# Score operands stacked piece by piece from separate buffers, with grouped row maxima, in an eight-core transformer kernel

## The diff under test

q's pieces get six buffers of their own: four in the space of `v_flat` and two in `diag_w2`, so k's copies no longer overwrite what q's copies read, and the copies of each piece wait for that piece alone. k's copies wait for k's pieces, and no longer for q's copies to land. The setting of v's ones and of its tail moves behind the landing of q's copies. The first of the butterfly loads now waits until all of k's copies have landed. Score parts of one tile of queries that are 128 or 256 wide share a PSUM bank over four or two heads, and one reduction takes their maxima; a group of four heads has 38 reductions in place of 48, in 10 loop steps in place of 12. The first scores start at step 13 in place of 15, the four butterfly products move from steps 10 to 16 to steps 8 to 14, and the turns of the butterfly weights start at step 52 in place of 56.

```diff
--- before.py
+++ after.py
@@ -76,8 +76,9 @@
     PER_CHUNK = 8
     CHUNKS = len(BLOCKS) // PER_CHUNK
 
-    SPARTS = [(h, q, a, min(a + HALF, (q + 1) * P)) for h in range(H) for q in range(NT)
-              for a in range(0, (q + 1) * P, HALF)]
+    SPARTS = [(h, HALF // (z - a), q, a, z) for g in range(H // HG) for q in range(NT)
+              for a, z in [(a, min(a + HALF, (q + 1) * P)) for a in range(0, (q + 1) * P, HALF)]
+              for h in range(g * HG, (g + 1) * HG, HALF // (z - a))]
 
 
     half_ends = [n // PER_CHUNK for n, (h, q, k) in enumerate(BLOCKS) if k == q and q % 4 == 3 and h % HG == HG - 1]
@@ -85,12 +86,12 @@
     unit_starts = [0] + [end + 1 for end in half_ends[:-1]]
 
     MAXES, LAG = len(SPARTS) * HG // H, 2
-    MAX_PER_STEP, LEAD = 4, 15
-    MAX_STEPS = MAXES // MAX_PER_STEP
+    MAX_PER_STEP, LEAD = 4, 13
+    MAX_STEPS = -(-MAXES // MAX_PER_STEP)
     STEPS = LEAD + CHUNKS + LAG + 1
-    UP_TURNS = H // HG * (MAX_STEPS + 2)
-
-    V_STEP, V_BANKS, UP_STEPS = 0, (4, 5), (10, 12, 14, 16)
+    UP_TURNS = H // HG * (MAX_STEPS + 2) + 4
+
+    V_STEP, V_BANKS, UP_STEPS = 0, (4, 5), (8, 10, 12, 14)
     MADE, SSM_LOADS = 8, 9
 
     J_PE = J - 6
@@ -268,12 +269,17 @@
         v_aug = v_flat[:, 0:V_COLS].rearrange("p (i h d) -> p i h d", i=NT, h=H)
         P_AT, P_RING = 16384 + V_COLS + 16, 4
 
-        rope_e, rope_r, qk_rest, pieces = [], [], [], []
+        rope_e, rope_r, qk_rest = [], [], []
         for at in (8192, P_AT):
             rope_e.append(part(at, T))
             rope_r.append(part(at + T, T))
             qk_rest.append(part(at + 2 * T, 2 * T).rearrange("p (e t) -> p e t", e=2))
-            pieces.append(part(at + 4 * T, PIECES * 2 * T, BF16).rearrange("p (n e t) -> p n e t", n=PIECES, e=2))
+
+        piece_at = [v_flat[:, T // 2 * i:T // 2 * (i + 1)].bitcast(BF16) for i in range(4)]
+        piece_at += [diag_w2[:, :, :].rearrange("p j c -> p (j c)")[:, T // 2 * i:T // 2 * (i + 1)].bitcast(BF16)
+                     for i in range(2)]
+        piece_at += [part(P_AT + 4 * T + T // 2 * i, T, BF16) for i in range(2 * PIECES)]
+        pieces = [[piece_at[2 * (m * PIECES + n):2 * (m * PIECES + n) + 2] for n in range(PIECES)] for m in range(2)]
         pT = [part(P_AT + i * PER_CHUNK * P, PER_CHUNK * P) for i in range(P_RING)]
         y_at = part(P_AT + P_RING * PER_CHUNK * P, NT * C).rearrange("p (i c) -> p i c", i=NT)
         oT = [part(P_AT + P_RING * PER_CHUNK * P + NT * C + HALF * i, HALF) for i in range(1)]
@@ -344,7 +350,8 @@
         rest1 = count("rest1", 4)
         piece2 = count("piece2", 4)
         piece3 = count("piece3", 4)
-        stacks_in = count("stacks_in", 4 * len(PIECE_OF[0]) + 1, 16)
+        q_stacks_in = count("q_stacks_in", 2 * len(PIECE_OF[0]), 16)
+        k_stacks_in = count("k_stacks_in", 2 * len(PIECE_OF[0]) + 1, 16)
         smax_psum = count("smax_psum", len(SPARTS))
         smax_read = count("smax_read", len(SPARTS))
         negm_ready = count("negm_ready", H // HG)
@@ -508,24 +515,22 @@
                 for i in range(ROWS):
                     if PIECE_OF[m][i] == n:
                         rows = slice(ROWS * e + i, KROWS, 2 * ROWS)
-                        stacks_in.step(sp.dma_start(stack[rows], pieces[m][:, n, e, :]))
+                        (q_stacks_in, k_stacks_in)[m].step(sp.dma_start(stack[rows], pieces[m][n][e]))
 
             for e in range(2):
-                wait(piece3, e + 1)
                 for n in range(PIECES):
+                    wait((piece1, piece2, piece3)[n], e + 1)
                     stack_piece(0, n, e)
-            wait(stacks_in, 2 * ROWS)
-            stacks_in.step(sp.dma_start(k_st[KROWS:NEAR].rearrange("n h t -> n (h t)"),
+            k_stacks_in.step(sp.dma_start(k_st[KROWS:NEAR].rearrange("n h t -> n (h t)"),
                                         ones_d.rearrange("a c -> (a c)").rearrange("(n x) -> n x", n=PIECES)))
-            wait(piece3, 3)
-            for n in range(PIECES):
-                stack_piece(1, n, 0)
-            for n in range(PIECES):
-                wait((piece1, piece2, piece3)[n], 4)
-                stack_piece(1, n, 1)
-
-
-
+            for e in range(2):
+                for n in range(PIECES):
+                    wait((piece1, piece2, piece3)[n], 3 + e)
+                    stack_piece(1, n, e)
+
+
+
+            wait(k_stacks_in, 2 * len(PIECE_OF[0]) + 1)
             sp.wait_ge(ev("mod_b_ready"), 2)
             sp.wait_ge(ev("mod_done"), 1)
             load("up_loads", X[:, :, :], by_rows("L1_ffn_W_expT"))
@@ -764,12 +769,12 @@
                 else:
                     act.wait_ge(qk_psum.sem, qk_psum.at(3 * m + 1))
                     src = qk_psum_c(m)
-                piece1.step(A(pieces[m][:, 0, e], src, ACT.Copy))
+                piece1.step(A(pieces[m][0][e], src, ACT.Copy))
 
             def second_piece(u):
                 m, e = divmod(u, 2)
                 act.wait_ge(rest1.sem, rest1.at(u + 1))
-                piece2.step(A(pieces[m][:, 1, e], qk_rest[m][:, e], ACT.Copy))
+                piece2.step(A(pieces[m][1][e], qk_rest[m][:, e], ACT.Copy))
 
             first_piece(0)
             second_piece(0)
@@ -1077,10 +1082,6 @@
                     own_(V.bn_stats(bn[:, i], X[:, i]))
 
             begins(dve, "qkv")
-            v_one = v_aug[:, :, :, DH:DH + 1].rearrange("p i h o -> p (i h) o")
-            V.memset(v_one, 1.0)
-            V.memset(v_flat[:, V_COLS:V_COLS + 16], 0.0)
-
             def times_cos(m):
 
                 wait(qk_psum, 3 * m + 2)
@@ -1102,13 +1103,13 @@
                     wait(roped, m + 1)
                 wait(piece1, u + 1)
                 src = rope_e[m] if e else qk_psum_c(m)
-                rest1.step(V.tensor_tensor(qk_rest[m][:, e], src, pieces[m][:, 0, e], ALU.subtract))
+                rest1.step(V.tensor_tensor(qk_rest[m][:, e], src, pieces[m][0][e], ALU.subtract))
 
             def third_piece(u):
                 m, e = divmod(u, 2)
                 wait(piece2, u + 1)
                 wait(rest1, u + 1)
-                piece3.step(V.tensor_tensor(pieces[m][:, 2, e], qk_rest[m][:, e], pieces[m][:, 1, e],
+                piece3.step(V.tensor_tensor(pieces[m][2][e], qk_rest[m][:, e], pieces[m][1][e],
                                             ALU.subtract))
 
             rest(0)
@@ -1139,12 +1140,18 @@
 
             begins(dve, "attend")
 
+            wait(q_stacks_in, 2 * len(PIECE_OF[0]))
+            v_one = v_aug[:, :, :, DH:DH + 1].rearrange("p i h o -> p (i h) o")
+            V.memset(v_one, 1.0)
+            V.memset(v_flat[:, V_COLS:V_COLS + 16], 0.0)
+
             def row_maxima(n):
 
-                h, q, a, z = SPARTS[n]
+                h, heads, q, a, z = SPARTS[n]
                 wait(smax_psum, n + 1)
-                smax_read.step(V.tensor_reduce(slots[:, h * NT + q, a // HALF:a // HALF + 1],
-                                               PS[:, max_bank(n), 0:z - a], AX_X, ALU.max))
+                parts = PS[:, max_bank(n), 0:heads * (z - a)].rearrange("p (h k) -> p h k", h=heads)
+                smax_read.step(V.tensor_reduce(
+                    slots[:, h * NT + q:(h + heads - 1) * NT + q + 1:NT, a // HALF:a // HALF + 1], parts, AX_X, ALU.max))
 
             def split_maxima(hg):
 
@@ -1274,8 +1281,8 @@
                     spread_w2()
                 advance(parts, at_step(st))
                 if hg < H // HG and j < MAX_STEPS:
-                    for n in range(MAX_PER_STEP):
-                        row_maxima(hg * MAXES + MAX_PER_STEP * j + n)
+                    for n in range(MAX_PER_STEP * j, min(MAX_PER_STEP * (j + 1), MAXES)):
+                        row_maxima(hg * MAXES + n)
                 if hg < H // HG and j == MAX_STEPS:
                     split_maxima(hg)
                 g = st - LEAD - LAG
@@ -1478,13 +1485,14 @@
 
             begins(pe, "attend")
             wait(rest1, 4)
-            wait(stacks_in, 4 * len(PIECE_OF[0]) + 1)
+            wait(q_stacks_in, 2 * len(PIECE_OF[0]))
+            wait(k_stacks_in, 2 * len(PIECE_OF[0]) + 1)
             pe.wait_ge(ev("gates_copied"), 1)
             pe.wait_ge(ev("mod_b_ready"), 2)
 
             def scores_for_max(n):
 
-                h, q, a, z = SPARTS[n]
+                h, heads, q, a, z = SPARTS[n]
                 if n % MAXES == 0 and n:
                     wait(negm_split, n // MAXES)
                 ring = len(MAX_BANKS) if n < MAXES else 2
@@ -1492,10 +1500,12 @@
                     wait(smax_read, n - ring + 1)
                 bank = max_bank(n)
                 diag = z == (q + 1) * P
-                last = mm(PS[:, bank, 0:z - a], q_st[0:KROWS, h, q * P:(q + 1) * P], k_st[0:KROWS, h, a:z],
-                          start=True, stop=not diag)
-                if diag:
-                    last = mm(PS[:, bank, z - a - P:z - a], identb[:, :], mask_qk[:, :], start=False, stop=True)
+                for i in range(heads):
```

(9 more changed lines are left out.)

## The program it belongs to

```python
def _L0_attn_ref(x, Wq_down, Wk_down, Wv_down, Wq_up_c, Wq_up_e, Wk_up_c, Wk_up_e, Wv_up, Wc):
    ...
    q = jnp.concatenate([q_c, _apply_rope(q_e, cos, sin)], axis=-1)
    k = jnp.concatenate([k_c, _apply_rope(k_e, cos, sin)], axis=-1)
    scores = jnp.einsum('bhqd,bhkd->bhqk', q, k) * scale
    scores = jnp.where(causal[None, None], scores, -jnp.inf)
    att = jax.nn.softmax(scores, axis=-1)
    y = jnp.einsum('bhqk,bhkd->bhqd', att, v)
    ...
x = x + ga * _L0_attn_ref(h, ...)        # layer 0: attention, then a small per-channel network
x = x + gb * _L0_ffn_ref(h, ...)
x = x + ga * _L1_attn_ref(h, ...)        # layer 1: state-space scan, then
x = x + gb * _L1_ffn_ref(h, ...)         # expand, butterfly (10 levels), gelu, butterfly, contract
```

## Where the time went without the edit

| | before |
|---|---|
| median of the executions timed | 654.77 us |
| the profiled execution, its own time | 659.89 us |
| its span on the slowest core (core 2) | 658.1 us |
| spans of the 8 cores | 648.4 to 658.1 us |
| TensorE, matmuls | 519.4 us busy, 79% of the span |
| VectorE | 436.2 us, 66% |
| ScalarE | 286.4 us, 44% |
| GpSimd | 296.4 us, 45% |
| mean DMA throughput | 49 GB/s |

### Its profile

How to read it: one execution, slowest core, us unless ns; L and a number is a source line. 1 busy time by engine, 2 the same in 40 slices (tenths; PEclk the granted TensorE clock), 3 DMA queues, 4 the chain that set the end, 5 groups by cost and what they waited for, 6 DMA issues and landing times.

```text
span 658.1 us, 9330 instructions; the slowest of 8 cores (648.4 to 658.1 us)
## 1 busy us (share of the span) xinstructions
PE 519.4 (79%) x3700; PEld 330.8 (50%) x3700; DVE 436.2 (66%) x748; ACT 286.4 (44%) x362; POOL 296.4 (45%) x210
## 2 busy tenths in 40 slices
PE   2999139798998989999799867666666666798998
PEld 2845125554555557666344325443444334484486
DVE  3247429578688851456775589999999999655011
ACT  0313001243234436864555364656666665445300
POOL 1000003199999400100100279999999999402000
PEclk9999659689699989999899785888999999889999
DMA  8924586000000000000000111111111110000001
GB/s 223 310 46 172 154 244 206 3 2 3 2 2 3 2 3 3 2 2 1 1 2 0 35 64 64 33 34 63 33 64 33 36 61 1 1 0 1 0 17 48
DMA packets 19681, 32.44 MB, mean 49 GB/s; under 512 B 4051, under 2 KB 12755, under 8 KB 19635
## 3 DMA queue, kind: packets, MB, share of 16 engines
q1 hardware_dynamic: 18406, 30.73, 15.6%
q10 hardware_dynamic: 1232, 1.12, 0.5%
HBM read 24.25 MB, written 1.21 MB: 39 GB/s over the span
## 4 chain that ended last, share of the span: by engine, by line
PE 49%; DVE 28%; issue 10%; DMA 6%; SPq 3%; ACT 3%; DVEq 0%; ACTq 0%
DVE arena L1307 7%; DVE arena L1295 6%; PE PS L1538 6%; PE PS L1495 6%; DVE slots L1146 5%; PE PS L1791 4%; PE PS L1781 4%; PE PS L1508 4%; DMA arena<-arena 3%; PE PS L1741 3%; SPq L511 3%; PE PS L1719 2%; PE PS L1368 2%; PE PS L1766 2%; DVE cos L1307 2%
## 5 line engine op out<-in xcount | busy, mean ns | idle before, releaser
L723 POOL TENSOR_TENSOR arena<-arena 128x1024 f32<-128x1024 f32 x64 | 149.7, 2365 | 54.0 <-DMA arena<-b_d 48.5
L1741 PE MATMUL PS<-ident,arena 128*128 128x128 f32 x448 | 78.5, 307 | 67.3 <-DVE arena L1295 58.4
L1307 DVE TENSOR_TENSOR_SCAN arena<-PS,arena 128x1024 f32<-128x1024 f32 x56 | 129.4, 2316 | 3.1 <-ACT PS L918 3.1
L1146 DVE TENSOR_REDUCE slots<-PS 128x1 f32<-128x512 f32 (+1 forms) x192 | 98.9, 557 | 48.1 <-PE PS L1498 33.7
L1741 PEld LDWEIGHTS PS<-ident,arena 128*128 128x128 f32 x448 | 58.2, 158 | 104.7 <-DVE arena L1295 44.9
L891 ACT ACTIVATE arena<-PS 128x1024 f32<-128x1024 f32 x72 | 73.7, 1024 | 84.2 <-PE PS L1508 60.3
L918 ACT ACTIVATE PS<-arena,a_neg 128x1024 f32<-128x1024 f32 x64 | 71.4, 1116 | 8.9 <-DVE arena L1307 7.5
L1495 PE MATMUL PS<-arena 96*128 96x512 bf16 (+1 forms) x192 | 65.3, 363 | 6.8 <-DVE n_pieces L1161 2.9
L1508 PE MATMUL PS<-arena 99*128 99x128 bf16 x576 | 59.9, 228 | 3.3 <-DMA arena<-n_pieces 3.3
L1538 PE MATMUL PS<-arena 128*32 128x128 f32 x1152 | 55.9, 293 | 0.0
L1508 PEld LDWEIGHTS PS<-arena 99*128 99x128 bf16 x576 | 44.2, 103 | 16.8 <-issue 6.6
(11 more groups left out here) (235 smaller groups left out, 945.6 us busy)
## 6 DMA issues: line engine op xcount, KB each, us to landing
arena<-b_d SPq DMA_DIRECT2D x16, 512.0 KB, 3.6
arena<-arena SPq DMA_DIRECT2D x24, 256.0 KB
z_first<-in_x SPq DMA_DIRECT2D x2, 512.0 KB, 8.1
arena<-in_WqT SPq DMA_DIRECT2D x1, 1024.0 KB, 12.0
arena<-in_WkT SPq DMA_DIRECT2D x1, 1024.0 KB, 14.5
w_in<-in_WvT SPq DMA_DIRECT2D x1, 1024.0 KB, 17.5
X<-in_L_ffn_W_expT SPq DMA_DIRECT2D x1, 1024.0 KB, 13.0
w_con<-in_L_ffn_W_con SPq DMA_DIRECT2D x1, 1024.0 KB, 9.6
```

The costliest lines, as they stand in the source:

```text
L723: u_ready.step(pool.tensor_tensor(u_r[n % URING], dtx[:, d], bb[(s + 1) % 2], ALU.mult))
L1146: smax_read.step(V.tensor_reduce(slots[:, h * NT + q, a // HALF:a // HALF + 1], PS[:, max_bank(n), 0:z - a], AX_X, ALU.max))
L1307: h_ready.step(V.tensor_tensor_scan(h_r[n % HRING], a_psum[n % 2], u_r[n % URING], 0.0, ALU.mult, ALU.add))
L1741: last = tr(PS[:, TURN_BANKS[n % len(TURN_BANKS)], d * P:(d + 1) * P], h_r[(s * DTL + d) % HRING][:, i * P:(i + 1) * P], ident[:, :])
```

## A guess before measuring

The prediction took a wait for copies to bound the kernel where the change acts. 13.5 + 1.5 + 1 = 16 us gained, less 1 for a wait on the butterfly's products, gave 640 us, 8 times in 10 within 635 to 649.

## On the chip

Faster: a run takes 2.6% less time than it did.

The changed kernel takes 638.1 us (median; 635.6 to 639.1) against 655.1 us: a ratio of 0.974, 95% interval 0.970 to 0.979, so 2.6% faster. The forecast was 640 us. In some executions of any of these kernels the cores of one die ran at a lower clock and the time was 2 to 4% longer; the ratios leave these out, and so do the times of the single experiments.

A forecast was written before the change was run, and what follows sets the result against it.

The forecast's parts named there:

- The start: Wait for q's and k's copies before the attention: 24 copies without a break take about 38 us, TensorE starts 13.5 us sooner.
- Holding the loads back: Butterfly loads after k's copies: they start as before, near 78.8 us, and should land before the products that need them.
- The forecast price: Strongest opposite case, mid-maxima: held loads make TensorE wait for the butterfly's path, handing back 16 us and 3 more: 658 us.
- The first group: Maxima of the first four heads, where VectorE sets the pace: shared maxima save 1.5 us, all of it counting.
- The loop: Later three groups of four heads, where TensorE sets the pace: shared maxima count 1 us in all, not 4.5.
- Behind the loop: Everything behind the attention: it moves forward with the attention, with no gain or loss of its own counted.

## Review

### Why the prediction was right

The time came out 1.9 us from the forecast of 640 us, but two of its terms were wrong by some 5 and 8 us in opposite directions. That it came out so close is luck.

**The main cause.** Two parts of the change make the kernel 17 us faster, about half each. With the copies changed and the loads held back alone it took 646.3 us, because TensorE waits 19.0 us for the stacked operands after k's last piece, not 28.1. With the shared score parts alone it took 644.1 us, because the loop from the first group's maxima to the last product with v takes 166.4 us, not 177.4. The start gains from separate buffers and from loads held back; the loop gains from handing fewer PSUM banks between TensorE and VectorE, 38 in place of 48 for each group of four heads.

**The start: right in mechanism, too large (13.5 us forecast, 8.9 measured).** The forecast let k's copies follow q's without a break, at the pace of q's twelve: 24 copies in 38 us. They took 42.5 on the slowest core. Their issue still pauses between q's two halves, from 45.35 to 47.91 us, and they end in a tail: after 170 to 175 GB/s up to 75 us, the last 6 us ran at 77. A pace read from a first issue to a last landing doesn't scale to twice the copies where the producer sets the issue.

**Holding the loads back: right.** Without that wait the attention started 4.7 us later, 23.9 us after k's last piece in place of 19.2; it is half of the 8.9 us, and the separate buffers are the other half. In the time the added wait is worth 1.9 us at the medians (640.0 us without it, 638.1 with it), which the intervals leave open. The forecast price, that TensorE would wait for the butterfly's path, wasn't paid. GpSimd began on the path at 92.3 us on core 7, where the same core began at 98.2 before, although the load that it waits for was issued 1.0 us later (81.5 us, 80.5 before); that load no longer shares the DMA engines with the copies. TensorE shows no wait for the path.

**The first group: 1.5 us forecast, 0.2 measured.** The forecast took the price of a reduction from its duration, 286 ns for 128 columns and 691 for 512. But reductions that don't wait overlap: on core 7 the medians from one start to the next are 198 and 608 ns. Four narrow ones cost 792 ns in a row, one wide one 608, so sharing saves 0.18 us, not 0.45; a pair of 256-wide ones, at 331 each, saves 0.05. That is 0.6 us for a group of four heads (2 x 0.18 + 4 x 0.05). VectorE's first reduction also comes 0.5 us later after TensorE's start, 2.9 us in place of 2.4, since it waits for four heads' products. The Trainium skill, "Vector Engine (DVE) Microarchitecture Reference", section 5.2, gives about 75 ns for an instruction after overlap, on top of a column rate of 1.04 ns. The trace agrees: 198 ns less 128 columns leaves 65, 608 less 512 leaves 75.

**The loop: 1 us forecast, 9.0 measured.** This is the step that failed. The forecast said that TensorE sets the pace behind the first group, and has the same products as before, and so counted almost nothing. Its matmuls were indeed busy for 102 of 112 us there. What it left out is that the two engines hand banks to each other, two banks in turn, and that TensorE puts scores and products with v between two parts. The timeline of VectorE on core 7 before the change shows it, at the start of a head:

```profile
160.83 0.29 DVE L1146 TENSOR_REDUCE slots<-PS 128x1 f32<-128x128 f32 x1 [0.38 <-PE PS L1498]
161.47 0.42 DVE L1146 TENSOR_REDUCE slots<-PS 128x1 f32<-128x256 f32 x1 [0.34 <-PE PS L1498]
162.15 0.56 DVE L1146 TENSOR_REDUCE slots<-PS 128x1 f32<-128x384 f32 x1 [0.26 <-PE PS L1498]
162.89 1.49 DVE L1146 TENSOR_REDUCE slots<-PS 128x1 f32<-128x512 f32 x3 [0.18 <-PE PS L1498]
```

The narrow parts come every 0.64 to 0.74 us, and VectorE, done after 0.29 or 0.42, waits in between (the bracket). Further on, at the wide parts, TensorE waits for VectorE in turn: over the loop its weight loads for these scores waited 13.6 us for VectorE, in 46 places. In the changed kernel, core 7:

```profile
147.76 2.97 DVE L1153 TENSOR_REDUCE slots<-PS 128x2 f32<-128x512 f32 x5
150.90 5.20 DVE L1153 TENSOR_REDUCE slots<-PS 128x1 f32<-128x512 f32 x8 [0.18 <-PE PS L1508]
156.34 1.89 DVE L1153 TENSOR_REDUCE slots<-PS 128x4 f32<-128x512 f32 x3 [0.23 <-PE PS L1508]
```

Every bank handed over now holds 384 or 512 columns, and most cover what TensorE does until the next; VectorE runs through for eight reductions. Summed over the loop, the groups before (core 7: busy us, mean ns, idle before them):

```profile
L1146 DVE TENSOR_REDUCE slots<-PS 128x1 f32<-128x512 f32 x72 | 48.9, 690 | 15.2 <-PE PS L1495 11.3 <-PE PS L1498 2.3
L1146 DVE TENSOR_REDUCE slots<-PS 128x1 f32<-128x384 f32 x24 | 13.3, 554 | 2.9 <-PE PS L1498 2.9
L1146 DVE TENSOR_REDUCE slots<-PS 128x1 f32<-128x256 f32 x24 | 10.2, 424 | 2.4 <-PE PS L1498 2.4
L1146 DVE TENSOR_REDUCE slots<-PS 128x1 f32<-128x128 f32 x24 | 6.8, 283 | 1.1 <-PE PS L1498 1.1
```

and in the changed kernel:

```profile
L1153 DVE TENSOR_REDUCE slots<-PS 128x1 f32<-128x512 f32 x72 | 46.9, 687 | 5.4 <-PE PS L1508 4.6 <-PE PS L1505 0.2
L1153 DVE TENSOR_REDUCE slots<-PS 128x1 f32<-128x384 f32 x24 | 12.9, 555 | 2.6 <-PE PS L1508 1.7
L1153 DVE TENSOR_REDUCE slots<-PS 128x2 f32<-128x512 f32 x12 | 8.2, 690 | 1.2 <-PE PS L1508 0.9
L1153 DVE TENSOR_REDUCE slots<-PS 128x4 f32<-128x512 f32 x6 | 4.2, 693 | 4.4 <-PE PS L1508 4.4
```

VectorE's idle time before its reductions, nearly all of it for TensorE, falls from 21.6 to 13.6 us and their busy time from 79.2 to 72.2. TensorE's idle time in the loop falls from 14.5 to 8.3 us (median of the cores). Its weight loads' waits for VectorE fall little, from 13.6 to 12.5 us.

It is the hand-overs that count. With the banks still shared, but a reduction for each head, so that only the number of VectorE's instructions went back, the kernel took 639.1 us and the loop 170.3. With every part alone in its bank again, at the changed kernel's ten steps for a group, it took 647.1 us and the loop 177.1. So of the 9.0 us some 7 hang on the hand-overs, up to 2 on the reductions and none on the number of steps. Core 7 alone says it more sharply, since its granted clock was nearly the same in all four kernels; the windows of its whole loop are, in this order, of before, changed, a reduction for each head in shared banks, and single parts five in a step (start:end, length, busy us of PE, PEld, which are TensorE's weight loads, DVE, ACT, POOL, then the granted clock, DMA share, GB/s):

```profile
118.88:296.06 177.18, 162.95 (x2236) 104.01 (x2236) 115.23 (x286) 88.37 (x103) 90.43 (x83) 0.95 0.01 3
107.13:276.32 169.19, 159.93 (x2236) 105.19 (x2236) 113.87 (x256) 88.14 (x103) 90.40 (x83) 0.95 0.03 9
107.98:277.42 169.44, 159.99 (x2236) 105.33 (x2236) 114.63 (x286) 88.25 (x103) 90.41 (x83) 0.95 0.02 4
108.30:285.64 177.34, 163.49 (x2236) 103.13 (x2236) 115.73 (x285) 88.23 (x103) 90.35 (x83) 0.96 0.01 3
```

At this clock the ten extra reductions of a group are worth 0.25 us over the loop and the hand-overs 7.9. 30 hand-overs fewer in the loop's three groups make 7 to 8 us about 0.23 to 0.26 us for each. How much of it is the turn-around of a bank between the engines, how much the score work that stands between two parts, and how much the place of the fifth part right behind the fourth, no run here separates; four single parts in each of twelve steps, with the copies changed, took the same 177.3 us on core 7.

**TensorE's clock is not the cause.** Windows of the loop on core 7, before (two lines) and changed (two lines); the granted clock is the third number from the end:

```profile
119.00:231.00 112.00, 101.99 (x1272) 59.14 (x1276) 88.49 (x184) 43.74 (x46) 88.06 (x82) 0.94 0.01 2
231.00:296.00 65.00, 60.84 (x972) 44.80 (x964) 26.73 (x102) 44.57 (x57) 2.36 (x1) 0.97 0.01 3
```

```profile
107.00:206.00 99.00, 92.03 (x1100) 54.84 (x1100) 83.62 (x148) 36.57 (x39) 82.47 (x80) 0.91 0.04 13
206.00:276.00 70.00, 67.58 (x1133) 50.30 (x1136) 30.38 (x108) 51.26 (x63) 7.94 (x4) 1.00 0.01 3
```

Weighted by length it is 0.95 in both kernels (0.94 x 112 + 0.97 x 65 over 177; 0.91 x 99 + 1.00 x 70 over 169), and this core's loop still became 8.0 us shorter, 177.2 to 169.2 us. The windows also show where: the stretch in which maxima are still computed became 13.0 us shorter on this core (111.7 to 98.7 us, to the end of the last group's maxima), but it ends six loop steps earlier, and the scores and products with v left behind it take 5.0 us more (65.5 to 70.5).

**Behind the loop** nothing was gained or given back, as forecast: 356.2 and 356.1 us.

### What to carry to other kernels

An engine that is 90% busy can still be paced by hand-overs: where two engines pass two buffers in turn and the producer does other work in between, fill each buffer to what covers that work, and count the hand-overs before the instructions. Price back-to-back instructions of VectorE by the distance of their starts, not by their durations. Where a copy ends a wait, keep transfers that nobody needs yet out of its way until it has landed; here that was worth 4.7 us of start for one added wait, though less in the time, where it isn't clear of the noise.

### What the runs showed of the hardware

- Transfers issued behind others, from the same engine, still slowed them: the same last copy, issued at 69.2 us, landed 11.9 us later alone and 17.9 us later with loads issued behind it.
- SBUF-to-SBUF copies with 8 destination rows ran at 170 to 175 GB/s with the DMA engines 52% busy; loads ran at 321 GB/s and 96% on the same core.
- At the end of the 2.0 us in which TensorE stood idle for the turning of the first group's maxima, its granted clock fell from 2.4 to 1.2 GHz on all eight cores of the changed kernel, for 6.8 to 20.5 us. The length differed from core to core in the same execution, and on five of them the clock fell once more in the loop, for 3.4 us. The loop took 165.5 to 165.6 us on the three cores with 6.8 and 3.4 us, and 168.2 to 169.3 on the others.
